# The last tile of a recommender tower: when its fields turn, who copies its grams, and which banks its top layers use

## The diff under test

It touches the last tile alone. The fields of its last two quads are turned at the end of the last two steps of the passes, and their spreads follow one step later. The last quad's x1 is turned into `top_bank`, so the two turns of x1 follow one another; VectorE copies the first of them out, ScalarE the second. The second `wides` pair of both grams is copied out by VectorE, the first by ScalarE. Each of the four parts of the first hidden layer, the two of the second, and the output has an accumulator in a bank (or half of a pair) of its own; the matmuls of the dense inputs and of x1's sums stand ahead of those of z2; ScalarE and VectorE take the relus in turn; and the second hidden layer goes by its inputs, in the order in which they come.

```diff
+def last_steps():
+    t, q = TILES - 1, QUADS - 1
+    steps = [("turn", t, q - 1, 0), ("last_turn", t, q, 0), ("gram", t, q - 1, 0)]
+    steps += [("last_dense", t, i, 0) for i in range(H1 - 1)] + [("gram", t, q, 0)]
+    steps += [("sum", t, m, 0) for m in range(0, FIELDS, SUM_GROUP)]
+    steps += [("last_z1", t, i, 0) for i in range(H1 - 1)] + [("last_dense", t, H1 - 1, 0), ("last_z1", t, H1 - 1, 0)]
+    steps += [("last_z2", t, i, 0) for i in range(H1)] + [("last_hidden", t, j, 0) for j in range(H1)]
+    return steps + [("last_y", t, 0, 0)]
...
-                if work[0][0] == "gram" and work[0][2] == QUADS - 1:
+                if work[0][0] == "gram" and work[0][2] == QUADS - 1 and work[0][1] < TILES - 1:
...
         steps += fillers
+        for q in range(QUADS // HALVES, QUADS):
+            if at == len(ticks) - 1 + q - QUADS // HALVES:
+                steps.append(("fields", TILES - 1, q, 0))
+                spreads.append(("spread", TILES - 1, q, 0))
         if con and con[2] == PASSES - 1:
             if not streams["chunks"]:
                 ready["chunks"] = at + 1
             for q in range(QUADS // HALVES):
-                streams["chunks"] += chunk_items(con[0], QUADS // HALVES * con[1] + q)
+                if con[:2] != (TILES - 1, HALVES - 1):
+                    streams["chunks"] += chunk_items(con[0], QUADS // HALVES * con[1] + q)
         at += 1
-    return steps
+    return steps + last_steps()
...
+        LAST_QUAD = ("gram", TILES - 1, QUADS - 1, 0)
+        last_acc1 = [sums[:, 0:TILE], sums[:, BANK:BANK + TILE], turn_bank[:, 0:TILE], wides[0][:, 0:TILE]]
+        last_acc2 = [wides[0][:, BANK:BANK + TILE], wides[1][:, 0:TILE]]
+        last_acc3 = wides[1][0:1, BANK:BANK + TILE]
...
+        def gram_out(s, g, h):
+            _, t, q, _ = s
+            first = q * QUAD_B + (2 * g + h) * QUAD * GROUP_B
+            return (gram[t % 2][:, :, first:first + QUAD * GROUP_B],
+                    wides[g][:, h * BANK:h * BANK + QUAD * GROUP_B * AUG].rearrange("n (b m) -> n m b", m=AUG))
...
-            sp.wait_ge(tops_out, TILES * TOP_FILLS)
+            sp.wait_ge(tops_out, (TILES - 1) * TOP_FILLS)
+            sp.wait_ge(last_y_out, 1)
...
+            def keep_turned(s):
+                n = quad_number(*s[1:3])
+                dve.wait_ge(turn_full, turn_fill[s] + 1)
+                for g in range(2):
+                    dve.wait_ge(wide_full[g], wide_fill[g]["gram", *divmod(n - 2, QUADS), 0] + 1)
+                nc.vector.tensor_copy(turned[n % 2][:, :, :].rearrange("p c n -> p (c n)"), turn_bank[:, :]).then_inc(turn_out, 1)
+            def keep_gram(s):
+                dve.wait_ge(wide_full[1], wide_fill[1][s] + 1)
+                dve.wait_ge(tops_full, top_fill(s[1] - 2, 2))
+                for h in range(2):
+                    last = nc.vector.tensor_copy(*gram_out(s, 1, h))
+                last.then_inc(wide_out[1], 1)
+            def keep_last(layer, i, h, bias, acc):
+                dve.wait_ge(last_full[layer], i + 1)
+                nc.vector.tensor_scalar(h[:, i, :], acc[i], bias[:, i:i + 1], 0.0, ALU.add, ALU.max).then_inc(last_out[layer][1], 1)
             for s in STEPS:
+                if s[0] == "turn" and s[1] == TILES - 1 and s[2] == QUADS - 2:
+                    keep_turned(s)
+                if s[0] == "gram" and s[1] == TILES - 1 and s[2] >= QUADS - 2:
+                    keep_gram(s)
+                if s[0] == "last_z2" and s[2] % 2 == 1:
+                    keep_last(0, s[2], h1, bt1, last_acc1)
+                if s[0] == "last_hidden" and s[2] == H1 - 1:
+                    keep_last(1, 1, h2, bt2, last_acc2)
...
+            def keep_last_turned():
+                n = TILES * QUADS - 1
+                act.wait_ge(last_turn_full, 1)
+                for g in range(2):
+                    act.wait_ge(wide_full[g], wide_fill[g]["gram", *divmod(n - 2, QUADS), 0] + 1)
+                copy(turned[n % 2][:, :, :].rearrange("p c n -> p (c n)"), top_bank[:, :]).then_inc(last_turn_out, 1)
             def keep_gram(s):
                 _, t, q, _ = s
                 if t == 1 and q == 0:
                     act.wait_ge(small_picked, len(groups))
-                for g in range(2):
+                for g in range(1 if t == TILES - 1 and q >= QUADS - 2 else 2):
                     act.wait_ge(wide_full[g], wide_fill[g][s] + 1)
                     if t >= 2:
                         act.wait_ge(tops_full, top_fill(t - 2, 2))
                     for h in range(2):
-                        first = q * QUAD_B + (2 * g + h) * QUAD * GROUP_B
-                        last = copy(gram[t % 2][:, :, first:first + QUAD * GROUP_B],
-                                    wides[g][:, h * BANK:h * BANK + QUAD * GROUP_B * AUG].rearrange("n (b m) -> n m b", m=AUG))
+                        last = copy(*gram_out(s, g, h))
                     last.then_inc(wide_out[g], 1)
+            def keep_last(layer, i, h, bias, acc):
+                act.wait_ge(last_full[layer], i + 1)
+                nc.scalar.activation(h[:, i, :], acc[i], ACT.Relu, bias=bias[:, i:i + 1]).then_inc(last_out[layer][0], 1)
+            def keep_last_y():
+                act.wait_ge(last_y_full, 1)
+                copy(y_sb[:, batch_rows(TILES - 1)], last_acc3).then_inc(last_y_out, 1)
...
                     keep_x1(s)
-                if s[0] == "turn":
+                if s[0] == "turn" and (s[1] < TILES - 1 or s[2] < QUADS - 2):
                     keep_turned(s)
+                if s[0] == "last_turn":
+                    keep_last_turned()
+                if s[0] == "last_z2" and s[2] % 2 == 0:
+                    keep_last(0, s[2], h1, bt1, last_acc1)
+                if s[0] == "last_hidden" and s[2] == H1 - 1:
+                    keep_last(1, 0, h2, bt2, last_acc2)
+                if s[0] == "last_y":
+                    keep_last_y()
                 if s[0] == "gram":
...
+            def turn_last(s):
+                _, t, q, _ = s
+                pe.wait_ge(x1_out, QUADS * t + q + 1)
+                wait_bank(tops_out, top_fill(t, 0))
+                for c in range(QUAD):
+                    last = transpose(top_bank[:, c * MAPS:(c + 1) * MAPS], x1[:, chunk_columns(q * QUAD + c)], eye_sb[:, :])
+                last.then_inc(last_turn_full, 1)
+            def part_cols(i):
+                return slice(i * 128, (i + 1) * 128)
+            def last_dense(s):
+                i = s[2]
+                pe.wait_ge(top_in, TOP_IN)
+                pe.wait_ge(x1_out, TILES * QUADS)
+                pe.wait_ge(turn_out, len(turn_fill))
+                if i == H1 - 1:
+                    pe.wait_ge(wide_out[0], wide_fill[0][LAST_QUAD] + 1)
+                mm(last_acc1[i], wt1[:, 2, part_cols(i)], dense_sb[:, batch_rows(TILES - 1)], start=True, stop=False)
+            def last_z1(s):
+                mm(last_acc1[s[2]], wt1[:, 0, part_cols(s[2])], gram[(TILES - 1) % 2][:, FIELDS, :], start=False, stop=False)
+            def last_z2(s):
+                pe.wait_ge(tops_out, top_fill(TILES - 1, 1))
+                mm(last_acc1[s[2]], wt1[:, 1, part_cols(s[2])], z2[:, :], start=False, stop=True).then_inc(last_full[0], 1)
+            def last_hidden(s):
+                j = s[2]
+                pe.wait_ge(last_out[0][j % 2], j // 2 + 1)
+                for i in range(H2):
+                    if j == 0:
+                        pe.wait_ge(wide_out[i], wide_fill[i][LAST_QUAD] + 1)
+                    last = mm(last_acc2[i], wt2[:, j, part_cols(i)], h1[:, j, :], start=(j == 0), stop=(j == H1 - 1))
+                    if j == H1 - 1:
+                        last.then_inc(last_full[1], 1)
+            def last_output(s):
+                for j in range(H2):
+                    pe.wait_ge(last_out[1][j], 1)
+                    last = mm(last_acc3, wt3[:, j:j + 1], h2[:, j, :], start=(j == 0), stop=(j == H2 - 1))
+                last.then_inc(last_y_full, 1)
...
                 _, t, q, _ = s
                 n = quad_number(t, q)
-                pe.wait_ge(turn_out, turn_fill["turn", t, q, 0] + 1)
+                if s == LAST_QUAD:
+                    pe.wait_ge(last_turn_out, 1)
+                else:
+                    pe.wait_ge(turn_out, turn_fill["turn", t, q, 0] + 1)
                 pe.wait_ge(turn_out, turn_fill["fields", t, q, 0] + 1)
...
                 if m0 == 0:
+                    if t == TILES - 1:
+                        pe.wait_ge(last_turn_out, 1)
```

More of the change, by code:

```diff
@@ L293, in build @@
         tops_full, tops_out = sem("tops_full"), sem("tops_out")
+        last_turn_full, last_turn_out = sem("last_turn_full"), sem("last_turn_out")
+        last_full, last_out = [sem(f"last_full{i}") for i in range(2)], [[sem(f"last_out{i}_{e}") for e in range(2)] for i in range(2)]
+        last_y_full, last_y_out = sem("last_y_full"), sem("last_y_out")
         block = ctx.enter_context(nc.Block())
@@ L873, in _ @@
```

(3 more changed lines are left out.)

## What the kernel has to compute

```python
e = jnp.stack([tbl_f[ids[:, f]] for f in range(39)], axis=1)      # 512 x 39 x 16
def layer(X0, Xi, W):                                             # W: (39 * mi) x 128
    z = jnp.einsum('bmd,bnd->bdmn', X0, Xi).reshape(B, 16, -1)
    return jnp.einsum('bdp,po->bod', z, W)
x1 = layer(e, e, W0)
x2 = layer(e, x1, W1)
z = jnp.concatenate([x1, x2], axis=1).sum(-1)                     # 512 x 256
h = jnp.maximum(jnp.concatenate([z, dense_ctx], axis=1) @ W_top1 + b_top1, 0.0)
h = jnp.maximum(h @ W_top2 + b_top2, 0.0)
y = h @ W_top3
```

## Where the time went without the edit

| | |
|---|---|
| time, median of 3 runs | 273.69 us (272.28 to 275.36) |
| the profiled execution: its own time | 269.8 us |
| its span in the profile | 267.9 us |
| TensorE busy | 231.7 us (86%) |
| VectorE busy | 163.9 us (61%) |
| ScalarE busy | 123.2 us (46%) |
| mean granted TensorE clock | 0.904 |

### One profiled run, no edit

The page is one execution under the profiler, slowest core; times in us unless marked ns, Lnnn a source line. Parts: engine busy times, 40 slices in busy tenths (PEclk is TensorE's granted clock), DMA queues, the critical chain, the costliest instruction groups (busy, mean ns, idle before and its releaser), DMA issues.

```text
span 267.9 us, 4577 instructions
## 1 busy us (share of the span) xinstructions
PE 231.7 (86%) x1679; PEld 178.5 (67%) x1679; DVE 163.9 (61%) x188; ACT 123.2 (46%) x227; POOL 120.7 (45%) x103
## 2 busy tenths in 40 slices
PE   1765458899998989996999999999899999975993
PEld 0654352465555457895887888897567988854983
DVE  2293643378997799929586995837798596100000
ACT  1645120223452378564367755555738435734003
POOL 4777777777887888987888700000000000000000
PEclk9996556579999999998999999999859999995799
DMA  5999104677612666664665560004667630000000
GB/s 143 279 292 308 8 6 135 185 174 177 189 20 71 184 177 186 165 180 140 183 177 146 166 179 26 0 0 130 195 182 184 183 89 0 4 0 2 0 2 0
DMA packets 17713, 32.59 MB, mean 122 GB/s; under 512 B 5109, under 2 KB 9885, under 8 KB 17691
## 3 DMA queue, kind: packets, MB, share of 16 engines
q1 hardware_dynamic: 14522, 31.48, 40.7%
q0 software_dynamic: 3168, 0.82, 3.2%
HBM read 7.52 MB, written 0.00 MB: 28 GB/s over the span
## 4 chain that ended last, share of the span: by engine, by line
PE 76%; DVE 9%; ACT 5%; issue 4%; DMA 3%; SPq 2%; DVEq 0%; ACTq 0%
PE sums L755 29%; PE top_bank L807 15%; PE wides L792 6%; PE top_bank L863 6%; PE wides L726 3%; PE turn_bank L765 3%; DVE gram L456 2%; PE top_bank L827 2%; DVE emb L469 2%; PE turn_bank L774 2%; PE wides L737 2%; DMA right<-left 2%; PE turn_bank L847 2%; SPq L406 2%; PE top_bank L817 1%
## 5 line engine op out<-in xcount | busy, mean ns | idle before, releaser
L421 POOL DMA_INDIRECT emb<-tbl,ids_sb x99 | 120.5, 1217 | 32.6 <-issue 29.9
L525 DVE TENSOR_TENSOR prod<-left,right 117x1024 f32<-117x1024 f32 (+1 forms) x54 | 65.9, 1220 | 9.5 <-PE sums L755 6.1
L532 DVE TENSOR_TENSOR prod_lo<-prod,prod_hi 117x1024 fp32r<-117x1024 f32 (+1 forms) x42 | 51.2, 1219 | 19.4 <-ACT prod_hi L606 19.2
L606 ACT CAST prod_hi<-prod 117x1024 fp32r<-117x1024 f32 (+1 forms) x42 | 44.4, 1058 | 13.1 <-DVE prod L525 10.2
L807 PE MATMUL top_bank<-gram,w_sb 128*128 128x128 f32 x312 | 40.6, 290 | 1.6 <-ACT gram L637 1.6
L807 PEld LDWEIGHTS top_bank<-gram,w_sb 128*128 128x128 f32 x312 | 39.2, 205 | 3.4 <-issue 3.0
L755 PE MATMUL sums<-prod_hi,pair_hi 117*128 117x512 f32 (+1 forms) x84 | 38.0, 453 | 1.9 <-issue 1.0
L755 PE MATMUL sums<-prod_hi,pair_lo 117*128 117x512 f32 (+1 forms) x84 | 34.1, 406 | 0.0
L755 PE MATMUL sums<-prod_lo,pair_hi 117*128 117x512 f32 (+1 forms) x84 | 34.0, 405 | 0.0
L637 ACT COPY gram<-wides 128x320 f32<-128x320 f32 x64 | 22.6, 439 | 20.1 <-PE wides L792 19.4
L755 PE MATMUL sums<-prod,x 117*128 117x512 f32 (+1 forms) x56 | 28.6, 637 | 0.0
(11 more groups left out here) (60 smaller groups left out, 226.9 us busy)
## 6 DMA issues: line engine op xcount, KB each, us to landing
right<-left SPq DMA_DIRECT2D x155, 156.0 KB
emb<-tbl,ids_sb POOLq DMA_INDIRECT x99
gram<-small SPq DMA_DIRECT2D x6, 240.0 KB, 4.3
wt<-W_top SPq DMA_DIRECT2D x1, 768.0 KB
wt<-W_top SPq DMA_DIRECT2D x1, 512.0 KB
x<-W_pairs SPq DMA_DIRECT2D x1, 351.0 KB
x<-W_mirror SPq DMA_DIRECT2D x1, 351.0 KB
dense_sb<-dense_t SPq DMA_DIRECT2D x1, 256.0 KB
```

The lines of the kernel that those rows point to most:

```text
L421: nc.gpsimd.indirect_dma_start(emb[t % 2][:, f, :], None, tables[f], bass.IndirectOffsetOnAxis(ap=ids_sb[:, t, f:f + 1], axis=0)).then_inc ...
L525: nc.vector.tensor_tensor(prod[n % PRODS][rows, :], left[t % 2][rows, half(h)], factor, ALU.mult).then_inc(products_ready, 1)
L532: nc.vector.tensor_tensor(prod_lo[n % LOS][rows, :], prod[n % PRODS][rows, :], prod_hi[n % HIS][rows, :].bitcast(F32), ALU.subtract).then_ ...
L606: copy(prod_hi[n % HIS][rows, :], prod[n % PRODS][rows, :]).then_inc(hi_ready, 1)
```

## Expected

TensorE was taken to bound the tail, in series with copies and relus. Savings of 3.7 us up to the sum, 1.9 from the clock and 3.1 in the top layers, 8.7 off 273.69, gave 265.0 us; range 262.3 to 268.8.

## On the chip

New time over old: 0.967, so faster.

The changed kernel takes 263.0 us (262.54 to 263.59, 4 runs) against 272.99 us (270.30 to 275.36, 4 runs) of the kernel before: ratio 0.967, 95% interval 0.959 to 0.975. That is 10.0 us less by the medians and 9.1 us by the ratio. Medians are taken over all executions and ratios over the fast ones alone, that is without those over 1.5% above the fastest of their kernel, so the two need not agree. A second comparison on another chip gave 262.7 us against 271.35 us, ratio 0.969 (0.963 to 0.975). The profiled executions are 6.7 us apart: 269.8 and 263.13 us, spans 267.9 and 261.3 us.

What follows compares the result with a forecast made beforehand.

Steps and rivals of the forecast that it cites:

- Top layers: Last tile's hidden layers and output: 8.4 us down to 5.3, 3.1 less, with relus overlapping matmuls and shared by two engines.
- From the last pass to the sum: From last pass's end to the sum over fields: sum starts near 243.4 instead of 247.09 us, 3.7 us less.
- the two turns of fields: Field turns put ahead of the last pass's end: moved, not saved, 0.38 us each, 0.76 us added there.
- The copies behind each gram: Copies out of each gram, shared by ScalarE and VectorE: two in series instead of four, 0.9 us with their signals.
- each gram: Each of the last two quads' grams on TensorE, before the sum over fields: 1.13 us at full clock.
- The two turns of x1: Last two quads' x1 turns, following one another through a second bank: 0.64 us each, 1.28 together, after 0.15 us.
- The clock: Sum over fields: TensorE nearly without gaps up to the second gram, full clock holds, 10.76 us becomes 8.9, 1.9 less.
- The total: Whole kernel: 8.7 us off 273.69, giving 265.0 us.
- The side on which it could have ended slower: Field turns and spreads stall last passes, clock falls through a 17 us sum over fields: 277 us; slower given 0.01.

## Looking back

### Why the prediction was right in its outcome and where a step of it missed

Forecast were 265.0 us, between 262.3 and 268.8, and faster with a chance of 0.95. Measured were 263.0 us, and in a second comparison 262.7. The main cause of the gain is that waits in series are gone from the tail: the stretch from the end of the last pass to the end of the copy of y, in which two quads are turned and made into grams, the sum over fields runs, and the top layers follow. The tail fell from 29.2 us to 21.5 us; 1.05 us were given back ahead of it, which leaves the 6.7 us that the profiled executions are apart.

- **Top layers, forecast 8.4 to 5.3 us: right, a little too small.** They fell to 4.97 us, 3.4 us less, and this is half of the traced gain. With the top layers changed alone the kernel took 268.62 us against 272.73, ratio 0.986 (0.982 to 0.991), and its trace shows 4.98 us. With one bank for all parts, four relus in a row (1.15 us) stood between the layers, and then two (0.64 us); with a bank for each, the matmuls that follow start as the inputs come, and one relu of 0.38 us is left in the chain. TensorE's waits in this stage fell from 2.6 us to 0.2. Most of the rest is work that moved: three of the four matmuls of the dense inputs, 0.67 us in all, now run between the grams.
- **From the last pass to the sum, forecast 3.7 us less with the field turns counted in: right in kind, 0.7 us too large.** The stretch fell from 10.00 to 5.94 us, but the last pass ends 1.05 us later, not 0.76: net 3.0 us. With the quads changed alone the trace shows 5.93 us. Three terms were short. The passes lose some 0.3 us besides the two turns of fields, 0.37 us each. The copies behind each gram were put at 0.9 us with their signals and took 1.06, twice, as VectorE's pair took 0.90 us and ScalarE's beside it 0.75. And each gram takes 1.20 us to its end, where 1.13 was read up to the start of the next matmul. The two turns of x1 were put at 1.43 us with what lies around them and came to 1.42, but on another path: one turn (0.65 us) and VectorE's copy of it (0.70), beside which the second turn ran. VectorE's copies out of TensorE's banks take longer than ScalarE's: 0.69 us for a turn against 0.59, and 0.486 us against 0.433 for a piece of a gram. The Trainium skill, "VectorE: DVE Perf Modes", section "The TRN2 errata", gives `120 + FD/Accel` cycles at 0.96 GHz to a VectorE copy from PSUM and `172 + FD/Accel` at 1.2 GHz to a ScalarE one, with FD the elements per partition; my estimate from it, with Accel at 1, is 0.66 and 0.57 us for 512 elements, and 0.46 and 0.41 us for 320. The traces agree on which engine is slower, and lie 0.01 to 0.04 us above those estimates.
- **The clock, forecast to stay at full after the change, for 1.9 us: this step missed.** It fell at 244.1 us, after TensorE had waited 1.06 us for the copies of the last gram, and the sum took 10.57 us, 0.2 less than before and not 1.9. The forecast looked at the waits up to the second gram and left out the one behind it. With four spare matmuls in that wait, and one ahead of the last gram, the clock stayed at full and the sum took 8.95 us; which of the two waits mattered wasn't separated. The Trainium skill, "TensorE: Matmul & The Clock Gate", section "A second HAM failure mode: psum-queue depth-cycling", tells of a kernel in which TensorE stands idle for short spells between groups of matmuls, often enough that its clock swings between both levels. The traces from the last pass to the sum agree: waits of 0.3 to 1.1 us and then a half clock, waits filled and a full one. The top layers of the kernel before do not: waits of 1.4 and 0.8 us brought no fall there.
- **How much of the gain is clock.** With the waits of the kernel before filled by spare matmuls, and nothing else changed, its tail lost 3.3 us (29.2 to 25.9), 1.5 ahead of the sum and 1.8 in it, and the kernel took 267.57 us against 271.35, ratio 0.987 (0.980 to 0.993). After the change 1.6 us of that price are still paid, so the clock is about 1.7 of the 6.7 us (3.3 less 1.6). Nearly all of it, 1.5 us, lies ahead of the sum, and the forecast had it inside its 3.7 us without naming it: those terms were added up at full clock, while in the kernel before the last turn of x1 took 1.10 us and the last gram 2.02, at half clock, against 0.64 and 1.13 one quad earlier. The top layers are 3.4 us, and the rest, 1.6 us, is waits between quads, net of the turns that only moved.
- **The total.** Forecast were 8.7 us; the traces show 6.7: the clock step was 1.7 us too large, the stretch to the sum 0.7 too large and the top layers 0.3 too small. The medians show 10.0 and, in the second comparison, 8.6 us, the ratios 9.1 and 8.4. So the forecast lies near the measured time by luck: what its steps had too much was made up for by 1.9 to 3.3 us that no stage of the traces has. They most likely come from a stretch far ahead of the change. Many runs of the kernel before lie in two groups, with spans near 268 us and near 270.5 us, and some above; the changed kernel's are nearly all near 261, in the second comparison 7.1 us below the shorter group. With the top layers changed alone, which leaves the code up to the last pass as it was, a trace shows the longer course: its clock from 20 to 60 us was 0.51 on average and not 0.62, and its last pass ended 2.5 us later. I expected a median near 266 us of the changed kernel on the second try, with some of its runs in the longer course; it was 262.7. Why none of its ten runs shows the longer span wasn't shown, and so neither was whether the gain beyond 6.7 us belongs to the change.
- **The side on which it could have ended slower**, field turns and spreads that stall the last passes and a clock at half through the whole sum, did not come: the last pass ended 1.05 us later, and the spreads took 0.48 us each on a VectorE that had been idle for 1.4 and 2.0 us before them.

### What to carry to other kernels

At the end of this kernel no next tile is left to fill a wait with, so copies and relus between two groups of matmuls stood in the chain with their full time. Banks of their own for the parts, copies and relus shared by two engines, and matmuls ordered by when their inputs come took much of that away; the runs show them in two lots, for the quads and for the top layers, and not each alone. Price the clock with every wait that is left, up to the last one ahead of the long stage, since waits of 0.3 and 1.1 us were followed here by 3.4 us at half. Compare stages in traces besides the medians: the medians here moved by 1.9 to 3.3 us more than the stages together did.

### What the runs showed of the hardware that was not expected

A stretch far ahead of the change ran in more than one way. From 20 to 60 us the mean granted clock was 0.62 in the profiled runs of the kernel before and of the changed one (each twice), and 0.51 in those of three further kernels (0.59 in a fourth). Their last passes ended later. In the changed kernel with its top layers as before it was 240.58 us, and with spare matmuls in the changed kernel's waits 242.75, against 238.14 in the changed kernel itself; with the top layers changed alone it was 239.63, and with spare matmuls in the waits of the kernel before 239.14, against 237.09. All use the same code in that stretch. The kernel before, and then the changed kernel with its waits filled:

```profile
20.00:60.00 40.00, 28.55 (x87) 17.86 (x88) 19.01 (x32) 10.71 (x19) 30.66 (x31) 0.62 0.51 140
```

```profile
20.00:60.00 40.00, 27.72 (x76) 16.96 (x77) 17.55 (x31) 10.05 (x17) 30.55 (x32) 0.51 0.50 134
```

In the second, TensorE started 76 instructions in the 40 us, and not 87. What makes the stretch take one course or the other wasn't tried.

Short waits don't always bring the clock down. In the kernel before TensorE waited 1.4 us for the relus of the first hidden layer, and 0.8 us for those of the second, and the clock stayed at 1.00 to the end:

```profile
260.00:262.00 2.00, 1.20 (x11) 1.01 (x10) 0.00 (x0) 0.70 (x3) 0.00 (x0) 1.00 0.00 0
...
264.00:266.00 2.00, 1.21 (x10) 0.67 (x8) 0.00 (x0) 0.62 (x2) 0.00 (x0) 1.00 0.00 0
```
